# Attention and quantized feed-forward: TensorE takes two key tiles a round, with three buffers for the exponentials

## The edit

TensorE's loop over eight key tiles becomes a loop over four rounds `m` of two tiles: scores of tile `2m`, sums of tiles `2m - 2` and `2m - 1`, scores of tile `2m + 1`, then a larger piece of projection work. `prob` has three buffers instead of two, and the exponentials wait for the sums of three tiles back. The squares now lie in `rot_s`, the normalised q and k in `rot_c`, and the quantized x in `x_v`; the waits follow. The loops of ScalarE, VectorE and GpSimd are put in another order, the transposes of the second weight tile move to the next step, and the store of the output stands after the transposing loads in SyncE's queue.

```diff
-        sq = sb("sq", [P, 2 * H, HD])
+        sq = rot_s[:].rearrange("p (h d) -> p h d", d=HD)
         ssq = sb("ssq", [P, 2 * H])
         ssqc = sb("ssqc", [P, 2 * H])
         rnorm = sb("rnorm", [P, 2 * H])
-        qkn = sb("qkn", [P, 2 * H, HD])
+        qkn = rot_c[:].rearrange("p (h d) -> p h d", d=HD)
...
-        prob = sb("prob", [P, 2, GH, NQ])
+        prob = sb("prob", [P, 3, GH, NQ])
...
-        xq = sb("xq", [P, D])
...
         def rotate_cosine(eng, t):
 
             wait(eng, "vec_qk", "qk", t)
-            wait(eng, "vec_norm", "norm", t - 1)
+            wait(eng, "act_qk", "hi", t - 1)
+            wait(eng, "lo", "lo_k", t - 1)
...
-                t = item(u, C4)
-                if t is not None:
-                    wait(sp, "vec_c4", "out", t)
-                    sp.dma_start(out[t * P:(t + 1) * P, :], y2[:, t % 2, :]).then_inc(d_out[t % 2], 16)
                 if u + 1 < TILES:
                     load_x(u + 1)
-                for w in weight_items(u):
+                for w in weight_items(u - 1)[1:] + weight_items(u)[:1]:
                     load_weight(w + 2)
                 t = item(u, 1)
                 if t is not None:
@@ -339,6 +335,10 @@
                         wait(sp, "pe_sc", f"s{KB - 1}1", (t // QT - 2) * GROUPS - 1)
                     sp.dma_start_transpose(k_columns(t), flat[:, K_BASE:2 * K_BASE]).then_inc(kT_landed(t)[0], 16)
                     sp.dma_start_transpose(q_columns(t), flat[:, 0:K_BASE]).then_inc(qT_landed(t)[0], 16)
+                t = item(u, C4)
+                if t is not None:
+                    wait(sp, "vec_c4", "out", t)
+                    sp.dma_start(out[t * P:(t + 1) * P, :], y2[:, t % 2, :]).then_inc(d_out[t % 2], 16)
...
-                    last = pe.matmul(pv[r:r + 2 * HD, :], vst[:, a % 2, j, hh, :], prob[:, j % 2, hh, :],
+                    last = pe.matmul(pv[r:r + 2 * HD, :], vst[:, a % 2, j, hh, :], prob[:, (a * KB + j) % 3, hh, :],
...
-                transposes(BB, xq, range(DC)).then_inc(S["pe_xT"], 1)
+                transposes(BB, x_v, range(DC)).then_inc(S["pe_xT"], 1)
...
-                weights = weight_items(u)
-                for j in range(KB):
+                weights, earlier = weight_items(u), weight_items(u - 1)
+                for m in range(KB // 2):
                     if a is not None:
-                        score(a, j)
-                    if j == 0:
+                        score(a, 2 * m)
+                    if m == 0 and ap is not None:
+                        output(ap, KB - 2)
+                        output(ap, KB - 1)
+                    if m > 0 and a is not None:
+                        output(a, 2 * m - 2)
+                        output(a, 2 * m - 1)
+                    if a is not None:
+                        score(a, 2 * m + 1)
+                    if m == 0:
                         gate(t2, 0)
-                    if j == 1:
+                        h_transposes(t3, tb, 0)
                         up(t2, 0)
-                        h_transposes(t3, tb, 0)
-                    if j == 2:
+                        if len(earlier) > 1:
+                            weight_transposes(earlier[1])
+                    if m == 1:
                         gate(t2, 1)
-                    if j == 3:
+                        h_transposes(t3, tb, 1)
                         up(t2, 1)
-                        h_transposes(t3, tb, 1)
-                    if j in (3, 7) and j // 4 < len(weights):
-                        weight_transposes(weights[j // 4])
-                    if j == 4:
+                    if m == 2:
+                        down(t3, 0)
+                        qk_projection(ta, t3)
                         attention_projection(t1)
-                    if j == 5:
-                        down(t3, 0)
-                    if j == 6:
-                        qk_projection(ta, t3)
+                        if weights:
+                            weight_transposes(weights[0])
+                    if m == 3:
+                        down(t3, 1)
                         x_transposes(tq)
-                        down(t3, 1)
-                    if j == 7:
                         v_projection(ta)
                         down(t3, 2)
-                    if j == 0 and ap is not None:
-                        output(ap, KB - 1)
-                    if j > 0 and a is not None:
-                        output(a, j - 1)
...
-                wait(act, "pe_pv", f"o{(j - 2) % KB}", a if j >= 2 else a - 1)
+                wait(act, "pe_pv", f"o{(j - 3) % KB}", a if j >= 3 else a - 1)
                 for p in range(2):
                     wait(act, "pe_sc", f"s{j}{p}", a)
-                    act.activation(prob[:, j % 2, 2 * p:2 * p + 2, :], scores[:, p, :, :], ACT.Exp,
+                    act.activation(prob[:, (a * KB + j) % 3, 2 * p:2 * p + 2, :], scores[:, p, :, :], ACT.Exp,
...
-                wait(act, "ssq", "ssq", t - 1)
-                act.activation(sq[:], qk[:].rearrange("p (h d) -> p h d", d=HD), ACT.Square)\
+                wait(act, "rot", "rot", t - 1)
+                act.activation(sq, qk[:].rearrange("p (h d) -> p h d", d=HD), ACT.Square)\
...
                 tq, t2, t3 = item(u, CQ), item(u, C2), item(u, C3)
-                weights = weight_items(u)
-                x_high(ta)
+                weights, earlier = weight_items(u), weight_items(u - 1)
+                if a is None:
+                    x_high(ta)
                 exps(a, 0)
+                attention_sums(ap)
+                exps(a, 1)
+                h_high(t3, 0)
                 tanh(t2, 0)
-                attention_sums(ap)
                 if weights:
                     weight_steps(weights[0])
-                exps(a, 1)
-                h_high(t3, 0)
+                exps(a, 2)
                 steps_of(tq, x_v[:], x_e[:], "vec_xq", "act_xe")
-                exps(a, 2)
-                tanh(t2, 1)
+                if a is not None:
+                    x_high(ta)
+                if len(earlier) > 1:
+                    weight_high(earlier[1])
                 exps(a, 3)
                 h_high(t3, 1)
+                tanh(t2, 1)
+                exps(a, 4)
+                if u < EARLY:
+                    square(ta)
+                qk_high(tb)
+                exps(a, 5)
+                steps_of(t2, h_v[:], h_e[:], "vec_hq", "act_he")
+                if len(weights) > 1:
+                    weight_steps(weights[1])
+                exps(a, 6)
+                if u >= EARLY:
+                    square(ta)
                 if weights:
                     weight_high(weights[0])
-                exps(a, 4)
-                if len(weights) > 1:
-                    weight_steps(weights[1])
-                exps(a, 5)
-                exps(a, 6)
-                steps_of(t2, h_v[:], h_e[:], "vec_hq", "act_he")
-                if u < EARLY:
-                    square(ta)
-                    qk_high(tb)
-                else:
-                    qk_high(tb)
+                exps(a, 7)
                 xq_high(tq)
-                exps(a, 7)
-                if u >= EARLY:
-                    square(ta)
-                if len(weights) > 1:
-                    weight_high(weights[1])
...
+                        waits_v()
...
-                        waits_out()
...
-                wait(dve, "rot", "rot", t - 1)
+                wait(dve, "ssq", "ssq", t)
...
-                wait(dve, "act_qk", "hi", t - 1)
-                wait(dve, "lo", "lo_k", t - 1)
-                dve.tensor_tensor(qkn[:], rot_c[:].rearrange("p (h d) -> p h d", d=HD),
+                dve.tensor_tensor(qkn, qkn,
...
-                quantize(x1[:, t % 4, :], xq[:], NB_D, 1e-12, (x_am, x_sc, x_ri, x_v, x_e), "vec_xq", t,
+                quantize(x1[:, t % 4, :], x_v[:], NB_D, 1e-12, (x_am, x_sc, x_ri, x_v, x_e), "vec_xq", t,
...
                 t2, t3, t4 = item(u, C2), item(u, C3), item(u, C4)
-                weights = weight_items(u)
-                ffn_residual(t4, 0, 1)
+                weights, earlier = weight_items(u), weight_items(u - 1)
+                if u > EARLY:
+                    squared_norms(tb)
+                first_norm(tq)
                 rotate_sine(tb)
-                ffn_residual(t4, 2)
-                first_norm(tq)
                 quantize_x1(tq, 0)
                 add_v_bias(tb)
-                quantize_x1(tq, 1, 2)
-                if u > EARLY:
-                    squared_norms(tb)
-                quantize_x1(tq, 3, 4)
                 if weights:
-                    weight_quantize(weights[0])
+                    weight_quantize(weights[0], *range(5))
+                quantize_x1(tq, 1)
+                ffn_residual(t4, 0)
+                quantize_x1(tq, 2)
+                ffn_residual(t4, 1)
+                quantize_x1(tq, 3)
+                ffn_residual(t4, 2)
+                quantize_x1(tq, 4)
                 gated(t2, 0, 0)
```

(118 more changed lines are left out.)

## What the kernel has to compute

```python
def attention(x):                       # per sequence and head
    q, k, v = split(x @ qkv_w.T + qkv_b)
    q, k = rotate(q, sin, cos), rotate(k, sin, cos)
    q = q / maximum(norm(q), 1e-12); k = k / maximum(norm(k), 1e-12)
    attn = softmax(einsum('bhqd,bhkd->bhqk', q, k) * HD ** -0.5)
    return einsum('bhqk,bhkd->bhqd', attn, v) @ out_w.T + out_b

def fp4_quant_dequant(x):               # blocks of 16 along the last dim
    scale = maximum(max(abs(xb)) / 6.0, 1e-12)
    return GRID[searchsorted(MID, abs(xb / scale))] * sign(xb) * scale

def ffn(x):                             # fp4_linear quantizes x and w
    return fp4_linear(silu(fp4_linear(x, w_gate)) * fp4_linear(x, w_up), w_down)

x = layernorm(x + attention(x)); x = layernorm(x + ffn(x))
```

## Where the time went without the edit

| | before |
|---|---|
| median of 3 runs | 1776.56 us |
| profiled execution, its own time | 1777.03 us |
| span of its trace | 1775.2 us |
| TensorE matmul busy | 1600.1 us (90%) |
| ScalarE busy | 1327.6 us (75%) |
| VectorE busy | 1295.8 us (73%) |
| GpSimd busy | 922.6 us (52%) |
| TensorE in the chain that ended last | 79% |

### Profiler output for the unedited kernel

How to read it: one execution, slowest core, us unless ns; L and a number is a source line. 1 busy time by engine, 2 the same in 40 slices (tenths; PEclk the granted TensorE clock), 3 DMA queues, 4 the chain that set the end, 5 groups by cost and what they waited for, 6 DMA issues and landing times.

```text
span 1775.2 us, 30240 instructions
## 1 busy us (share of the span) xinstructions
PE 1600.1 (90%) x10402; PEld 783.0 (44%) x10402; DVE 1295.8 (73%) x2767; ACT 1327.6 (75%) x1758; POOL 922.6 (52%) x754
## 2 busy tenths in 40 slices
PE   4467878999999999999999999999999989999665
PEld 2212222444444444444454444454444444444554
DVE  3534443788788887888788886888788866666996
ACT  1267778888788887888788878888788878887221
POOL 5764446666656665666566565656566641111110
PEclk9989889999999999999999999999999999999997
DMA  3322212232222232222222222322122221111100
GB/s 84 61 55 52 51 48 61 61 67 67 61 57 61 55 68 61 59 60 57 64 67 61 58 58 58 67 64 61 42 68 67 64 58 37 38 37 40 37 30 12
DMA packets 237016, 99.22 MB, mean 56 GB/s; under 512 B 160576, under 2 KB 228032, under 8 KB 236864
## 3 DMA queue, kind: packets, MB, share of 16 engines
q1 hardware_dynamic: 236864, 97.30, 22.5%
HBM read 38.01 MB, written 25.69 MB: 36 GB/s over the span
## 4 chain that ended last, share of the span: by engine, by line
PE 79%; DVE 8%; ACT 6%; issue 5%; POOL 1%; DMA 0%; SPq 0%; DVEq 0%; POOLq 0%; ACTq 0%
PE bank L386 31%; PE pv L378 27%; PE scores L366 15%; ACT prob L540 4%; PE bank L453 3%; PE bank L392 3%; DVE h_v L683 1%; DVE h_am L675 1%; ACT h_e L588 1%; DVE h_v L686 1%; POOL rnorm L978 1%; ACT sq L555 0%; DVE h_ri L681 0%; DVE rot_s L736 0%; ACT qk L566 0%
## 5 line engine op out<-in xcount | busy, mean ns | idle before, releaser
L540 ACT ACTIVATE prob<-scores 128x1024 f32<-128x1024 f32 x1024 | 991.0, 1024 | 229.3 <-PE scores L366 221.2
L378 PE MATMUL pv<-prob,vst 128*32 128x512 f32 x4096 | 560.6, 620 | 1.1
L366 PE MATMUL scores<-qT,kT 64*128 64x512 f16 x2048 | 335.3, 391 | 68.8 <-ACT prob L540 37.9
L230 POOL TENSOR_TENSOR qk<-qkn,qk 128x512 f16<-128x512 f32 x114 | 169.3, 1505 | 369.1 <-ACT qk L566 369.1
L978 POOL TENSOR_TENSOR rnorm<-ssqc,mhalf 128x32 f32<-128x32 f32 x64 | 352.5, 5508 | 5.9 <-DVE qkn L753 0.6
L366 PEld LDWEIGHTS scores<-qT,kT 64*128 64x128 f16 x2048 | 66.6, 94 | 541.5 <-ACT prob L540 401.6
L386 PE MATMUL bank<-wgu_hi,xqT_hi 128*128 128x352 f32 x512 | 196.4, 384 | 26.6 <-DVE xqT_lo L808 20.4
L1002 POOL TENSOR_TENSOR ve<-mv,epsb 128x1 f32<-128x1 f32 x128 | 57.0, 445 | 298.3 <-DVE mv L786 153.6
L386 PE MATMUL bank<-wgu_lo,xqT_hi 128*128 128x352 f32 x512 | 170.4, 333 | 0.0
L386 PE MATMUL bank<-wgu_hi,xqT_lo 128*128 128x352 f32 x512 | 170.0, 332 | 0.0
L386 PE MATMUL bank<-wqkv_hi,xT_hi 128*128 128x512 f32 (+1 forms) x256 | 107.3, 419 | 55.4 <-DVE xT_lo L708 45.6
(11 more groups left out here) (84 smaller groups left out, 2775.6 us busy)
## 6 DMA issues: line engine op xcount, KB each, us to landing
attn_outT<-osb SPq DMA_DIRECT2D x64, 256.0 KB, 2.8
xT_s<-in_xT SPq DMA_DIRECT2D x64, 128.0 KB, 2.3
oraw<-attn_outT SPq DMA_DIRECT2D x128, 64.0 KB
osum<-inverse_sums SPq DMA_DIRECT2D x128, 64.0 KB
xb<-in_x SPq DMA_DIRECT2D x64, 128.0 KB, 2.1
out<-y SPq DMA_DIRECT2D x64, 128.0 KB, 1.8
h<-in_gate_up_w SPq DMA_DIRECT2D x11, 128.0 KB, 2.1
kT<-qk SPq DMA_TRANSPOSE x64, 3.3
```

Source lines behind the costliest of these rows:

```text
L230: eng.tensor_tensor(dst, qkn[:, heads, None, :].broadcast_to([P, H, 2, HD]), high_slots(t)[:, which, :, :, :], ALU.subtract).then_inc(S["l ...
L366: last = pe.matmul(scores[:, p, ab, :], kT[rows, k_pair + p, j * P:(j + 1) * P], qT[rows, q_pair + p, :], start=True, stop=True, tile_posi ...
L378: last = pe.matmul(pv[r:r + 2 * HD, :], vst[:, a % 2, j, hh, :], prob[:, j % 2, hh, :], start=j == 0, stop=j == KB - 1, tile_position=(0, r))
L540: act.activation(prob[:, j % 2, 2 * p:2 * p + 2, :], scores[:, p, :, :], ACT.Exp, scale=SM_SCALE).then_inc(S["act_exp"], 1)
```

## On the chip

The kernel after takes 1649.6 us (median of 4 runs, 1647.58 to 1650.0) against 1776.14 us for the kernel before beside it. The span of the profiled execution is 1648.0 us.

The account below looks back on a forecast made before the run. TensorE was taken to bound the long middle stretch; fewer changes of matmul kind save 50 to 75 us, less a third for ScalarE and nothing from the ends, about 40 to 45 us: 1,732 us, range 1,695 to 1,785.

Parts of the forecast that it names:

- TensorE bounds the middle and gains by fewer changes of kind: Long middle stretch: TensorE busy 392.6 of 400 us; two fewer matmul-kind changes a round save 0.8 to 1.2 us a unit.
- ScalarE takes a third of the gain back: Rounds of a unit: ScalarE, 83.6% busy, may hold TensorE with late exponentials; a third taken off the 50 to 75 us.
- Nothing from the ends: Stretches outside the long middle: the change was given no gain there.
- 23.8 us for every unit: All units: one repeat of 23.81 us in the middle was taken for 64 units, about 1,524 us.
- the added waits of the shared buffers matter little: Squares in rot_s, norm in rot_c, x_v: waits added on VectorE and GpSimd, which have 19% and more idle.

## Afterwards

### Why the prediction was wrong

The kernel became 127 us, 7.1%, faster. The main cause, some 60 to 70 us of it, is that TensorE changes less often between score, sum and projection matmuls: with the sums of one key tile at a time put back in the kernel after, and the waits that this brings taken off, a unit of attention (four heads, 512 queries) is 23.64 us instead of 22.31. The second cause, about 59 us, is that waits are gone that stood at each new sequence and in the first units. One ScalarE step moved in the kernel before brought 34 us of them, another 11 us; for the rest the new orders and the third buffer are argued and not tried one by one. The prediction had none of these 59 us.

- **That TensorE bounds the middle and gains by fewer changes of kind: right, the unit sized too small.** The forecast took 0.10 to 0.15 us a change, 0.8 to 1.2 us a unit, and 50 to 75 us for 64 units. Eight changes fewer measured 1.33 us, 0.166 each; with four put in again, and both sums left together, it was 0.14 each. That its total holds the 60 to 70 us is luck in part: the price was too low, and only 54 of the 64 units gain, since the first ones were bound by other things. The ordinary unit went from 23.81 to 22.31 us, 1.50 in all. The 0.17 us above 1.33 are the wait for ScalarE's exponentials that the kernel before had once in a unit.
- **What such a change is, as far as the runs tell.** A change of operands within one tile shape shows no cost: in the kernel after, two transposes stand between two projections of their shape, and from the last projection matmul before them to the second behind them pass 0.54 us (1006.73 to 1007.27), just what two projection matmuls (0.16 each) and two transposes (0.11 each) take by their starts elsewhere. Sums and projections are both f32 in the trace and differ in shape, and there the first sum starts 0.25 us behind the last gate matmul instead of 0.16. Shape and operands were not varied apart from each other in a run. The Trainium skill, TensorEngine Tiling (Array Packing), section Key Properties, says that "Changing tiling mode (not just tile) drains the TensorE". The runs agree in that each change costs time, here between scores in tiles of 64 rows, sums in tiles of 32 columns and projections in the whole array. They add the price, 0.14 to 0.17 us.
- **That ScalarE takes a third of the gain back: a step that failed.** Nothing was taken back. After, ScalarE was busy 362.3 of 400 us, 91%, and TensorE 399.9 of the same 400. A busy share says nothing of a wait by itself. What counts is whether each exponential finds its scores and a free buffer in time, and the two exponentials of a tile (1.94 us) fit in the time of two sums (1.86 us) and the scores next to them. This rests on the third buffer: with two, TensorE waited in front of the second scores of each round, the unit took 26.5 us and the kernel 1922.6.
- **"Nothing from the ends", and 23.8 us for every unit: the step that failed.** This is the larger of the two, 59 us that the sum put at nothing. The repeat of one ordinary unit was multiplied by 64. At each of seven new sequences in the kernel before TensorE waited 2.9 to 4.9 us for the transposing loads of the last key tile, and six of the units there lasted 28.2 to 29.7 us. It was to be seen in the middle stretch: of the 7.4 us of 400 in which TensorE was not busy, 7.2 were two such waits. The rest of a long unit's excess is the lower clock behind the wait, 0.54 over 3.46 us at one of them. With one step of ScalarE (the rounding of q and k, which those loads need) moved forward in the kernel before, and nothing else, the kernel took 1743.02 us, 34 us less.
- **The first units were left out too.** The first eight are 26.6 us shorter after. With TensorE's one-tile order put back in the kernel after they stayed short, 157.5 us together against 161.0 after and 187.6 before; so TensorE's order has no part in it. ScalarE waited there for VectorE's part of a weight tile, and the exponentials stood behind that. With that one step behind the next exponentials in the kernel before, three of the first four units fell from 23.9 to 20.9 us, the first eight by 12.5 us in all, and the kernel by 11 us. How the other 14 us are shared among VectorE's order, the earlier squares and the third buffer stays open.
- **That the added waits of the shared buffers matter little: right.** VectorE's and GpSimd's waits did not reach TensorE in the middle, where it was busy 399.9 of 400 us.
- **The tail is 9 us longer**, 150 us after the last copy of `pv` instead of 141. TensorE waits there for VectorE in front of a gate projection 27.0 us in eight waits, before 20.4. The wait is for the transposed x, and TensorE's new order does the transposes of x behind the second chunk of the down projection instead of in front of it. In the four kernels with that order the tail is 148.9 to 150.8 us, in the four with the transposes in front 140.9 to 141.8; one of these is the kernel after with small pieces moved between the sums and the second scores, where this wait is gone. So some 8 us are left to gain, though the transposes were not moved alone.

The sum: 26.6 us in the first units, about 32 in the long units behind them, about 77 in the ordinary and last units (46 times 1.50 and eight times 1.0), less 9 in the tail, is 127 us. Of the 77, 61 are 46 times 1.33 us for the changes of kind, 8 are 46 times the 0.17 us of waiting, and the last eight units' 8 were not taken apart.

The orders belong closely together. TensorE's one-tile order among the other engines' new ones took 1789.8 us, more than the kernel before, since TensorE waited 1.4 us in each unit for VectorE's gated halves; with the output projection moved ahead of the down projection the waits were 0.6 us and the time 1752.05 us.

### What to carry to other kernels

Where TensorE is bound and its work is of several tile shapes, count the changes of tile shape in a period and group work of one shape, as far as buffers allow; here each change cost 0.14 to 0.17 us. Before a unit's time is multiplied, list the length of every unit: the ones that stand out name waits which an average busy share hides. And in a fixed order of steps, put a step that waits for another engine behind the work that a third engine needs.

### What was not expected of the hardware

- Two sums back to back take 1.86 us to the next scores, not twice 1.00: the same 16 matmuls, with one change less behind them.
- VectorE did the same 2767 instructions in 1129.6 us instead of 1295.8. Some took much longer in the kernel before while GpSimd worked on tensors of its own. One pair of lines of VectorE and GpSimd, kernel before:

```profile
1017.46 1.30 DVE L681 TENSOR_SCALAR x_ri<-x_ri 128x16 f32<-128x16 f32 x1
1017.43 1.29 POOL L238 TENSOR_TENSOR rot_c<-qk,cosb 128x512 f32<-128x512 f32 x1
```

It lasted as long as GpSimd's instruction beside it. In the kernel before this step of VectorE took over 1.1 us in 33 of 64 tiles, each time beside that GpSimd instruction, and 0.16 to 0.45 us in the others. In the kernel after it took 0.16 to 0.18 us in all 64, though in 48 of them GpSimd was at work on `rnorm`; so not every instruction of GpSimd beside it goes with the long time. Nothing was run to show the cause, and VectorE did not set the time in the middle.
